# Self-attention's probability copies and the "argument plus one" move to ScalarE, one key product moves into the self-attention rounds, and the next batch's front pieces are dealt to other slots

### Which function is being tuned?

```python
inner = einsum('bhtd,bhsd->bhts', q, k) - tq * swapaxes(tk, -1, -2)
arg = maximum(-curv * inner, 1.0 + 1e-07)
dis = sqrt(1.0 / curv) * arccosh(arg)      # ln(arg + sqrt((arg - 1) * (arg + 1)))
scores = 1.0 / (eps + dis) + causal_bias
out = softmax(scores, axis=-1) @ v
...
k = (ctx @ Wk + bk); v = (ctx @ Wv + bv)   # cross-attention's keys and values, per batch
```

### Which lines change?

The copies of the self-attention's transposed probabilities go from VectorE (`turned`) to ScalarE (`self_turned`). The hyperbolic `arg + 1` goes from GpSimd to ScalarE, and GpSimd's `with_bias` waits until VectorE is through with the product that uses it. The eighth key product (`keys_group(b, 7)`) goes from behind the projection into round `s == NC + 1` (7) of the self-attention; the last quarter of the last values product takes its place behind the transposes. The q, k, v products 3 to 5 go to later slots, the rotation 2 to an earlier one, and most key products one slot later; at two places ScalarE copies the keys out ahead of the cross-attention's probabilities.

```diff
...
-FRONT_PE = {(0, 1): [("qkv_half", 0)], (0, 3): [("qkv_rest", 0), ("qkv", 1)], (1, 1): [("qkv", 2)], (1, 3): [("qkv", 3)],
-            (2, 0): [("qkv", 4)], (3, 0): [("qkv", 5)], (3, 2): [("keys", 0)], (4, 0): [("keys", 1)],
-            (4, 2): [("keys", 2)], (5, 0): [("keys", 3)], (5, 1): [("turn_qk", 0)], (5, 2): [("turn_qk", 1)],
-            (5, 3): [("turn_qk", 2)], (6, 0): [("keys", 4)], (6, 1): [("turn_qk", 3)], (6, 2): [("turn_qk", 4)],
-            (6, 3): [("turn_qk", 5)], (7, 3): [("keys", 5)]}
-FRONT_DVE = {(1, 0): [("rotate", 0)], (1, 3): [("rotate", 1)], (1, 4): [("add_squares", 0)], (2, 0): [("rotate", 2)],
+FRONT_PE = {(0, 1): [("qkv_half", 0)], (0, 3): [("qkv_rest", 0), ("qkv", 1)], (1, 1): [("qkv", 2)], (2, 0): [("qkv", 3)],
+            (3, 0): [("qkv", 4)], (3, 2): [("keys", 0)], (4, 0): [("qkv", 5)], (4, 2): [("keys", 1)], (5, 0): [("keys", 2)],
+            (5, 1): [("turn_qk", 0)], (5, 2): [("turn_qk", 1)], (5, 3): [("turn_qk", 2)], (6, 0): [("keys", 3)],
+            (6, 1): [("turn_qk", 3)], (6, 2): [("turn_qk", 4)], (6, 3): [("turn_qk", 5)], (7, 0): [("keys", 4)],
+            (7, 3): [("keys", 5)]}
+FRONT_DVE = {(1, 0): [("rotate", 0)], (1, 3): [("rotate", 1)], (1, 4): [("add_squares", 0), ("rotate", 2)],
              (2, 3): [("add_squares", 1), ("rotate", 3)], (2, 4): [("add_squares", 2)],
...
              (5, 4): [("keys_turned", 0)], (6, 4): [("keys_turned", 1)]}
-FRONT_ACT = {(2, 0): ("values", 0), (3, 0): ("values", 1), (3, 2): ("keys_out", 0), (4, 0): ("keys_out", 1),
-             (4, 2): ("keys_out", 2), (5, 0): ("keys_out", 3), (5, 1): ("turned", 0), (5, 3): ("turned", 2),
-             (6, 0): ("keys_out", 4), (6, 1): ("turned", 3), (6, 3): ("turned", 5), (7, 3): ("keys_out", 5)}
+FRONT_ACT = {(3, 0): ("values", 0), (3, 2): ("keys_out", 0), (4, 0): ("values", 1), (4, 2): ("keys_out", 1),
+             (5, 0): ("keys_out", 2), (5, 1): ("turned", 0), (5, 3): ("turned", 2), (6, 0): ("keys_out", 3),
+             (6, 1): ("turned", 3), (6, 3): ("turned", 5), (7, 0): ("keys_out", 4), (7, 3): ("keys_out", 5)}
+FRONT_FIRST = ((5, 0), (6, 0))
...
                     elif n == 5:
-                        pe.wait_ge(vs_ready.sem, vs_ready.at(b, 1))
+                        pe.wait_ge(k_ready.sem, k_ready.at(b, 1))
                 for kc in {None: range(KC), 0: range(KC // 2), 1: range(KC // 2, KC)}[part]:
...
                     pe.wait_ge(ctx_loaded.sem, ctx_loaded.at(b, 16))
+                    pe.wait_ge(vs_ready.sem, vs_ready.at(b, 1))
+                elif g == 1:
                     pe.wait_ge(vs_ready.sem, vs_ready.at(b, 2))
-                elif g in (4, 5):
-                    pe.wait_ge(q_turned.sem, q_turned.at(b, 2 * (g - 3)))
-                elif g < 7:
+                elif g in (3, 4):
+                    pe.wait_ge(q_turned.sem, q_turned.at(b, 2 * (g - 2)))
+                elif g == 7:
+                    pe.wait_ge(s_shifted.sem, s_shifted.at(b, N_SDOT))
+                else:
                     pe.wait_ge(k_ready.sem, k_ready.at(b, g))
...
                 if r == 0:
-                    pe.wait_ge(k_ready.sem, k_ready.at(b, 4 + t))
+                    pe.wait_ge(k_ready.sem, k_ready.at(b, 3 + t))
                 elif r == 1:
...
-            def values_group(b, j, prev):
-
-                if j == 0:
-                    pe.wait_ge(k_ready.sem, k_ready.at(b, 7))
-                elif j == 1 and prev is not None:
-                    pe.wait_ge(x2_ready.sem, x2_ready.at(prev, NT))
-                else:
-                    pe.wait_ge(v_ready.sem, v_ready.at(b, j))
-                for kc in range(KC):
+            def values_group(b, j, prev, parts=range(KC)):
+
+                if parts[0] == 0:
+                    if j == 0:
+                        pe.wait_ge(k_ready.sem, k_ready.at(b, 7))
+                    elif j == 1 and prev is not None:
+                        pe.wait_ge(x2_ready.sem, x2_ready.at(prev, NT))
+                    else:
+                        pe.wait_ge(v_ready.sem, v_ready.at(b, j))
+                for kc in parts:
                     mm = nc.tensor.matmul(ps_y[0:CT, :], ctx_t[:, kc, j * CT:(j + 1) * CT], w_v[:, kc, :],
                                           start=(kc == 0), stop=(kc == KC - 1))
-                mm.then_inc(v_done.sem, 1)
+                if parts[-1] == KC - 1:
+                    mm.then_inc(v_done.sem, 1)
...
                     values_group(b, s - 2, prev)
+                elif s == NC + 1:
+                    keys_group(b, 7)
...
                         self_weigh(b, s - 2, prev)
+                pe.wait_ge(k_ready.sem, k_ready.at(b, 2 * KC))
                 spread_sums(b, 0)
...
                         project(bank[t], w_proj, t, kc)
-                values_group(b, NC - 1, prev)
+                values_group(b, NC - 1, prev, range(KC - 1))
                 for t in range(NT):
...
                     mm.then_inc(act_tr.sem, 1)
-                keys_group(b, 7)
+                values_group(b, NC - 1, prev, range(KC - 1, KC))
                 pe.wait_ge(act_ready.sem, act_ready.at(b, 2 * NT))
-                pe.wait_ge(k_ready.sem, k_ready.at(b, 2 * KC))
                 for c in range(KC):
...
                                                ALU.add, ALU.min, neg_max[:, u:u + 1]).then_inc(s_shifted.sem, 1)
-
-            def turned(b, s):
-                t, c = SELF_QUADS[s]
-                if s >= 2:
-                    dve.wait_ge(pv_done.sem, pv_done.at(b, s - 1))
-                for j in range(t + 1):
-                    dve.wait_ge(p_tr.sem, p_tr.at(b, TURNS[s] + j + 1))
-                    nc.vector.tensor_copy(prob_s[:, s % 2, j], ps_t[j][0:TT, 0:4 * TT]
-                                          .rearrange("p (i n) -> p i n", i=4)).then_inc(pt_ready.sem, 1)
...
                     fill(b, s, prev)
-                    turned(b, s - 1)
                 inverses(b, 0)
...
+            def self_turned(b, s):
+                t, c = SELF_QUADS[s]
+                if s >= 2:
+                    act.wait_ge(pv_done.sem, pv_done.at(b, s - 1))
+                for j in range(t + 1):
+                    act.wait_ge(p_tr.sem, p_tr.at(b, TURNS[s] + j + 1))
+                    nc.scalar.copy(prob_s[:, s % 2, j], ps_t[j][0:TT, 0:4 * TT]
+                                   .rearrange("p (i n) -> p i n", i=4)).then_inc(pt_ready.sem, 1)
+
             def middle(b):
-                for u in range(NU):
-                    t, h = UNITS[u]
-                    nk = (t + 1) * TT
-                    if u == ROOT_AT:
-                        act.wait_ge(hyp_sq_ready.sem, hyp_sq_ready.at(b, 1))
-                        nc.scalar.activation(hyp, hyp, ACT.Sqrt).then_inc(hyp_root_ready.sem, 1)
-                    if u == LN_AT:
-                        act.wait_ge(hyp_sum_ready.sem, hyp_sum_ready.at(b, 1))
-                        nc.scalar.activation(hyp, hyp, ACT.Ln).then_inc(hyp_ln_ready.sem, 1)
-                    act.wait_ge(s_shifted.sem, s_shifted.at(b, u + 1))
-                    row = rows_s[:, u % NSELF, 0:nk]
-                    nc.scalar.activation(row, row, ACT.Exp,
-                                         bias=neg_max[:, u:u + 1], scale=-1.0,
-                                         accum_out=row_sums[:, 0, t * H + h:t * H + h + 1]).then_inc(p_ready.sem, 1)
-                    if u >= 8 and u % 4 == 3:
-                        self_out(b, u // 4 - 2)
+                for s in range(NQ):
+                    for u in range(4 * s, 4 * s + 4):
+                        t, h = UNITS[u]
+                        nk = (t + 1) * TT
+                        if u == ROOT_AT:
+                            act.wait_ge(hyp_sq_ready.sem, hyp_sq_ready.at(b, 1))
+                            nc.scalar.activation(hyp, hyp, ACT.Sqrt).then_inc(hyp_root_ready.sem, 1)
+                        if u == LN_AT:
+                            act.wait_ge(hyp_sum_ready.sem, hyp_sum_ready.at(b, 1))
+                            nc.scalar.activation(hyp, hyp, ACT.Ln).then_inc(hyp_ln_ready.sem, 1)
+                        act.wait_ge(s_shifted.sem, s_shifted.at(b, u + 1))
+                        row = rows_s[:, u % NSELF, 0:nk]
+                        nc.scalar.activation(row, row, ACT.Exp,
+                                             bias=neg_max[:, u:u + 1], scale=-1.0,
+                                             accum_out=row_sums[:, 0, t * H + h:t * H + h + 1]).then_inc(p_ready.sem, 1)
+                    if s >= 1:
+                        self_turned(b, s - 1)
+                    if s >= 2:
+                        self_out(b, s - 2)
+                    if s == NQ - 1:
+                        keys_out(b, 7)
+                self_turned(b, NQ - 1)
                 for s in (NQ - 2, NQ - 1):
                     self_out(b, s)
-                keys_out(b, 7)
                 for c in range(0, KC, 2):
...
```

(29 more changed lines are left out.)

### What did one profiled run look like?

How to read it: one execution, slowest core, us unless ns; L and a number is a source line. 1 busy time by engine, 2 the same in 40 slices (tenths; PEclk the granted TensorE clock), 3 DMA queues, 4 the chain that set the end, 5 groups by cost and what they waited for, 6 DMA issues and landing times. The chain is left out here.

```text
span 3028.6 us, 37757 instructions
## 1 busy us (share of the span) xinstructions
PE 2484.8 (82%) x12584; PEld 1340.0 (44%) x12584; DVE 1936.2 (64%) x5516; ACT 1144.9 (38%) x3132; POOL 1181.5 (39%) x1105
## 2 busy tenths in 40 slices
PE   6888989889898988888765977878888787786766
PEld 3455555555555555454543433333343333342322
DVE  3576566666666666666645766767667675766644
ACT  1355262553626436263531333322323333332222
POOL 2121111212111121112013656666666666666664
PEclk9899899999999999899777989999989899897988
DMA  4000001000010000000014978999998999999998
GB/s 158 27 1 13 21 1 33 1 13 21 1 33 1 13 21 13 21 2 7 1 64 159 353 282 307 363 341 356 344 358 324 364 350 341 351 346 350 344 373 318
DMA packets 158049, 514.37 MB, mean 170 GB/s; under 512 B 16960, under 2 KB 27200, under 8 KB 157856
## 3 DMA queue, kind: packets, MB, share of 16 engines
q0 software_dynamic: 129024, 469.82, 41.4%
q1 hardware_dynamic: 27248, 40.62, 4.0%
q10 hardware_dynamic: 1584, 1.52, 0.2%
HBM read 504.56 MB, written 7.34 MB: 169 GB/s over the span
## 5 line engine op out<-in xcount | busy, mean ns | idle before, releaser
L1541 PE MATMUL e_ps_out<-e_rows,e_diag 128*128 128x512 f32 x1792 | 890.0, 647 | 269.6 <-ACT e_diag L1812 165.7
L1489 POOL DMA_INDIRECT e_rows<-in_experts,e_idx x896 | 900.4, 1005 | 523.8 <-issue 309.3
L1541 PEld LDWEIGHTS e_ps_out<-e_rows,e_diag 128*128 128x128 f32 x1792 | 363.8, 208 | 747.2 <-issue 631.4
L1701 DVE CUSTOM_DVE_ANT_0 e_rows<-e_rows,xn_all 128x512 f32<-128x512 f32 x896 | 568.2, 688 | 153.1 <-DMA e_rows<-in_experts,e_idx 104.4
L1812 ACT ACTIVATE e_diag<-ident_f,e_weight 128x128 f32<-128x128 f32 x896 | 286.3, 390 | 577.4 <-DVE e_weight L1712 196.7
L914 DVE SCALAR_TENSOR_TENSOR ring<-ps_s,mask 112x750 f32<-112x750 f32 x256 | 232.9, 937 | 215.3 <-PE ps_s L517 160.6
L1084 ACT ACTIVATE ring<-ring,neg_max 112x750 f32<-112x750 f32 x256 | 233.4, 914 | 169.2 <-DVE neg_max L924 169.2
L528 PE MATMUL ps_t<-ident,ring 112*125 112x112 f32 x1536 | 229.6, 288 | 72.1 <-ACT prob_t L1092 54.9
L924 DVE CUSTOM_DVE_ANT_0 ring<-ring,mask_bias 112x750 f32<-112x750 f32 x256 | 274.6, 1120 | 0.0
L1092 ACT COPY prob_t<-ps_t 125x336 f32<-125x336 f32 x512 | 200.9, 440 | 187.3 <-PE ps_t L528 186.8
L528 PEld LDWEIGHTS ps_t<-ident,ring 112*125 112x125 f32 x1536 | 203.4, 196 | 153.8 <-ACT ring L1084 84.3
(11 more groups left out here) (183 smaller groups left out, 2969.5 us busy)
## 6 DMA issues: line engine op xcount, KB each, us to landing
e_rows<-in_experts,e_idx POOLq DMA_INDIRECT x896
ctx_t<-in_ctx_t SPq DMA_DIRECT2D x8, 1500.0 KB, 6.9
e_w_q<-in_ffn_wq SPq DMA_DIRECT2D x16, 256.0 KB
x_in<-in_x SPq DMA_DIRECT2D x8, 448.0 KB, 3.7
x_dram<-x SPq DMA_DIRECT2D x8, 448.0 KB, 3.1
acc<-x_dram SPq DMA_DIRECT2D x7, 512.0 KB, 7.3
out<-acc SPq DMA_DIRECT2D x14, 256.0 KB
w_qkv<-in_w_qkv_t SPq DMA_DIRECT2D x3, 1024.0 KB, 9.9
```

Of the source, the lines that this page charges most:

```text
L1489: pool.indirect_dma_start(rows[:, v % RING, k, :], None, table[:, :], bass.IndirectOffsetOnAxis(ap=idx[:, e:e + 1], axis=0))\
L1541: mm = nc.tensor.matmul(ps_out[t % 2][:], diag[:, HU * (v % ND) + k, :], rows[:, v % RING, k, D:], start=(s == 0 and k == 0), stop=(s == S ...
L1701: last = nc.vector.tensor_tensor_reduce(down, down, xn_all[:, t, :], 1.0, 0.0, ALU.mult, ALU.add, hidden[:, b, k:k + 1])
```

### What were the times without the change?

| what | value |
|---|---|
| device time, median of 3 | 3024.57 us |
| the profiled execution: its time / its span | 3030.45 us / 3028.6 us |
| granted TensorE clock, mean over the span | 0.907 |
| TensorE busy (PE) | 2484.8 us, 82% |
| VectorE busy (DVE) | 1936.2 us, 64% |
| ScalarE busy (ACT) | 1144.9 us, 38% |
| GpSimd busy (POOL) | 1181.5 us, 39% |
| ScalarE Exp of 112x750, one | 914 ns |
| GpSimd "argument plus one", L1182, 112x1344, one | 4056 ns, 8 times |
| VectorE shift of one unit, L924, 112x750, most of them | 0.93 us |
| one key product, eight matmuls 128x375, L381 | 2.70 to 2.79 us |
| VectorE copy of self-attention's probabilities, L832, 112x448, one | 616 ns, 96 times |

### Did it help?

New time over old: 0.9536, so faster.

The changed kernel takes 2888.91 us (median of 9 runs, 2871.19 to 2893.99) against 3027.52 us (median of 10 runs): 0.9536 of the time before, 95% interval 0.9515 to 0.9557, about 140 us or 4.6% faster. That is outside the forecast range, on the fast side.

What follows compares the result with a forecast made beforehand. The prediction took TensorE to bound both attention stages. Its terms, 6 + 2.5 + 1.5 + 2, made 12 us a batch, 84 us over 7 batches, less 5, giving 2945 us, 8 in 10 between 2910 and 2988.

Steps and rivals of the forecast that it cites:

- the price of the clock: Matmuls slow after waits: 2.2 us a batch behind cross round 1's wait for rotation 2, perhaps 1 more through the projection.
- TensorE's program is almost gapless: Both attention stages: TensorE bounds them, so time goes only where it idles or runs at a low clock; no size.
- Cross rounds 1 to 4, 6 us: Cross round 1: rotation 2 earlier and product 3 after it save 4.1 + 2.2, about 6 us a batch.
- Rounds 5 to 7, 2.5 us: Later cross rounds: pieces pushed on, a key product filling round 7's wait for ScalarE; 2 to 3 us a batch.
- Argument plus one at the start of the middle, 1.5 us: Start of the middle: moved from GpSimd to ScalarE, shortening VectorE's shift and TensorE's wait; net 1 to 2 us.
- End of the rounds, projection and queries, 2 us with 1 for the clock: Self-attention's end: key product fills 2.60 us, keys' wait of 0.76 goes; 1 of about 3 counted, clock perhaps 1 more.
- Moving the copies frees no time by itself: Self-attention's rounds: TensorE, not VectorE, is the limit, so moving the copies gains nothing alone.
- The rival, ScalarE as the new limit: TensorE waits for ScalarE, 1 us in each of 8 self rounds over 8 batches; 3060 us; slower given 0.05.
- "7 batches", less 5 for waits that come back: Whole attention: 7 batches pass all four places, 84 us together; 5 us taken off for returning waits.

### Why the forecast's direction was right and its size wrong

The change made the kernel 140 us faster (0.9536 of the time before), because TensorE, which sets the time in both attentions, waits less for the other engines and, as a result, keeps its full clock. In one batch its idle time fell from 20.95 to 9.19 us and its busy time, for the same 1223 matmuls, from 163.34 to 155.03 us, as the granted clock rose from 0.94 to 1.00. The new deal of the front pieces, the next batch's products and rotations that fill the cross-attention's rounds, is the larger part: with it alone undone the kernel took 2994.95 us, 0.9872 of the time before, so that it carries about 102 of the 140 us. The key product in self-attention round 7 carries about 36 us (undone alone: 0.9656), the copies of the transposed probabilities on ScalarE about 15 (undone alone: 0.9587). These sum to more than 140 us, with the argument plus one not yet counted, so their gains overlap.

The end of the attention in the traces says the same: it comes 108.4 us later with the front alone undone, 42.7 with the key product and 17.6 with the copies, 168.7 together against the 142.8 of the whole change. What they share is the projection behind the self-attention: with the key product undone it runs partly at the lower clock in all six full batches of the trace, with the front or the copies undone in four of six.

The forecast was 2945 us, 12 us a batch over 7 batches less 5. The profile gives 20 us for a batch. The step that failed most is the price of the clock: of its 12 us the forecast had 3.2 for matmuls that run slow behind a wait (2.2 behind the wait for rotation 2, 1 in the projection), and the busy time of the same matmuls fell by 8.31 us. For the waits it had the other 8.8 us, and the idle time fell by 11.76. Step by step:

- **"TensorE's program is almost gapless."** This step failed too. TensorE was idle for 20.95 us of 184.29 in a batch, and the waits view would have said so; the forecast priced five waits that it had picked from the timeline (4.12, 1.53, 2.10, 2.60 and 0.76 us) and never summed the rest. The waits of the key copies ahead of the q and k transposes (2.3 us in two waits, now 0.9) were not in its sum at all.
- **Cross rounds 1 to 4, 6 us.** Held: 6.8 us, the wait of 4.12 us, the matmuls of 5.88 us now 3.69, and a wait of 1.25 us in round 4, less a new wait of 0.68 us. With rotation 2 alone moved earlier in the kernel before, only 3.75 us of this came, since the next product then waited for the next rotation; product and rotation had to move together.
- **Rounds 5 to 7, 2.5 us.** Mis-sized: 1.3 us in rounds 5 and 6 and 4.4 us in round 7 and up to the next batch's first scores. Of the 4.4, 1.4 us are scores and a key product that no longer run partly at the half clock (1.60 and 3.52 us, now 0.90 and 2.79). The timeline showed these durations; the forecast counted the waits only.
- **Argument plus one at the start of the middle, 1.5 us.** Held: 1.8 us in the batch compared. VectorE's shift fell from 3.78 to 0.93 us once GpSimd was idle beside it. The Trainium skill, "SBUF — State Buffer", section "SBUF: two separate sides", has VectorE, in an operation with two inputs from SBUF, and GpSimd, in one that reads SBUF, exclude each other from a port pair for a whole instruction. The trace agrees in the main: the slow shift began 0.57 us after GpSimd's operation of 4.12 us and ended 0.23 us behind it. It doesn't agree to the letter, as a shift held back until GpSimd had finished would have needed its 0.93 us from there; GpSimd's times in the profile are rough, and what the shift did meanwhile isn't shown.
- **End of the rounds, projection and queries, 2 us with 1 for the clock.** This is the term that was off most: 5.8 us. The filled wait gave 0.8 and the queries 0.7 as thought, but the spread of the softmax sums and the projection fell from 13.22 to 8.93 us, 4.3 us by the clock. With the key product put back behind the projection, a wait of 2.40 us and the low clock (mean 0.66 over 13.2 us) came back together. The Trainium skill, "TensorE: Matmul & The Clock Gate", section "Part 1: The HAM clock gate", states that the array runs at 1.2 GHz after idling and at 2.4 GHz after sustained activity. The traces agree with the two levels: behind the waits of 2.60 and 0.52 us the sixteen projection matmuls take 9.70 us, part of them at the lower level, and at 2.4 GHz they take 7.12 us.
- **"Moving the copies frees no time by itself."** Nearly: true of the filled rounds, whose length did not change, but not of the two rounds at the end. With the copies back on VectorE the kernel took 2908.49 us; in the batch looked at 0.8 us went at the end of the rounds and 1.7 us in the projection.
- **The rival, ScalarE as the new limit.** It did not come. In the self-attention's rounds TensorE waited 2.60 us for ScalarE before and 0.25 and 0.55 us after, and its waits for ScalarE's cross probability copies fell from 6.3 to 2.7 us in a batch.
- **"7 batches", less 5 for waits that come back.** Seven was about right, as 142.8 us are 7.1 times 20.07: the six full periods between the second batch and the eighth gained 20.4 us each on average, the first batch 4.2 and the last, up to the experts, 15.8. One wait did come, 1.85 us ahead of the queries' product, but it replaced a product of 2.70 us.

That the clock is a cost by itself, on top of the wait, is shown by adding work: with three throwaway products, 24 matmuls a batch whose results nobody reads, put into its waits, the kernel before took 0.9862 of its own time. The added matmuls took 8.3 us in a batch, the idle time fell by 7.4, and the period was still 4.8 us shorter.

What stays open is what exactly keeps the clock up through the projection. One throwaway product in self-attention round 7 of the kernel before left a wait of 0.71 us where the key product leaves 0.25, and spread and projection took 8.9 us in one of six batches, 10.6 in three and 12.2 in two. With two more throwaway products earlier in the batch they were no faster, 12.2 to 12.3 us in five of six and 10.6 in the other. With the changed self-attention, whose wait is 0.25 us, but the front dealt as before, they were slow in four of six batches. So neither the last wait nor the earlier ones alone decide it.

The argument plus one was not tried by itself, and its share rests on the traces. From the first hyperbolic scores to the first values product the changed kernel takes 12.3 us, as do the three experiments that keep the operation on ScalarE. The kernel before takes 14.1 us in four of six batches and 15.5 and 16.0 in the other two; in these two the wait of 2.10 us is followed by weighted sums of 2.47 us instead of 1.36, so here too a wait can cost by the clock. The three experiments built on it take 14.1 to 16.0 us.

### What carries over to other kernels?

On an engine that bounds a stage, sum all its waits from the waits view before pricing a change; do not pick the large ones from the timeline. Price a TensorE wait together with the matmuls behind it: compare their duration with the same matmuls elsewhere, and count the difference as part of the wait. When a piece waits on another engine, move the pair, product and consumer, and look at the next pair in the chain, which may be the next to wait.

### What did the runs show of the hardware that was not expected?

- Work that nobody reads made the kernel faster: 8.3 us of added matmuls a batch (24, at the 2.8 us that eight of them take) and 4.8 us less time for that batch (179.52 against 184.29 us), since the granted clock of the period rose from 0.94 to 0.98.
- Waits that look harmless are enough: in the kernel before, single waits of 1.16 and 1.53 us in round 7 stood ahead of matmuls that ran partly at the lower clock (eight key matmuls 3.52 us, elsewhere 2.79). With a throwaway product in their place and two others elsewhere in the batch, waits of 0.26 and 0.29 us were left there, and the same matmuls took 2.79 us.
